# Shared-key attention: the softmax sums of a unit through memory, GpSimd scaling the results, no transposes of the results

**Profile.** The page is one execution under the profiler, slowest core; times in us unless marked ns, Lnnn a source line. Parts: engine busy times, 40 slices in busy tenths (PEclk is TensorE's granted clock), DMA queues, the critical chain, the costliest instruction groups (busy, mean ns, idle before and its releaser), DMA issues. The chain is left out here.

```text
span 4889.4 us, 74839 instructions
## 1 busy us (share of the span) xinstructions
PE 4336.1 (89%) x27888; PEld 2741.4 (56%) x27888; DVE 2996.7 (61%) x4451; ACT 2392.3 (49%) x3721; POOL 2015.5 (41%) x1795
## 2 busy tenths in 40 slices
PE   8998799987998699986998799999999688898987
PEld 7887444435886444435887577777777532333332
DVE  2113477744555577744553588888888568677772
ACT  2112377762322377762222588888888432333222
POOL 2112577764443577764443320101000266566662
PEclk9999799998999899998999899999999897998988
DMA  5442433312222433312222311112010310111111
GB/s 213 162 151 108 131 93 105 104 37 98 93 91 68 126 102 105 97 44 93 92 94 74 125 37 44 35 33 62 26 32 26 117 43 26 35 54 42 61 35 52
DMA packets 214446, 387.10 MB, mean 79 GB/s; under 512 B 34704, under 2 KB 78608, under 8 KB 206896
## 3 DMA queue, kind: packets, MB, share of 16 engines
q1 hardware_dynamic: 214064, 381.88, 24.4%
HBM read 278.99 MB, written 102.76 MB: 78 GB/s over the span
## 5 line engine op out<-in xcount | busy, mean ns | idle before, releaser
L740 DVE CUSTOM_DVE_ANT_0 at_unused<-at_score,at_mask 128x1024 f32<-128x1024 f32 x512 | 606.7, 1215 | 293.4 <-PE at_score L566 236.3
L721 ACT ACTIVATE at_probs_t<-at_flat,at_key_bias 128x512 f32<-128x512 f32 x1024 | 648.3, 684 | 266.8 <-PE at_flat L584 252.8
L652 POOL TENSOR_TENSOR at_pair<-at_probs_t 128x512 f32<-128x512 f32 x512 | 641.4, 1285 | 163.0 <-ACT at_probs_t L721 152.2
L1077 DVE CUSTOM_DVE_ANT_0 at_probs<-at_score,at_mask 128x1024 f32<-128x1024 f32 x512 | 617.3, 1220 | 108.5 <-PE at_score L917 82.3
L932 PE MATMUL at_half<-at_ident,at_probs 128*128 128x128 f32 x4096 | 569.4, 283 | 58.3 <-issue 44.0
L1036 ACT ACTIVATE at_probs<-at_probs,at_low 128x1024 f32<-128x1024 f32 x512 | 594.2, 1161 | 0.2 <-DVE at_low L1077 0.2
L932 PEld LDWEIGHTS at_half<-at_ident,at_probs 128*128 128x128 f32 x4096 | 453.4, 144 | 186.2 <-DVE at_probs_t L1067 93.7
L584 PE MATMUL at_flat<-at_q_st,at_k_st 128*128 128x512 f32 x1024 | 423.2, 454 | 31.3 <-ACT at_probs_t L721 17.9
L2298 POOL TENSOR_TENSOR mix_y<-mix_r_t,mix_state 128x512 f32<-128x512 f32 x256 | 328.1, 1286 | 248.2 <-DVE mix_state L2465 199.2
L1032 ACT COPY at_probs_t<-at_half 128x512 f32<-128x512 f32 x608 | 347.8, 589 | 166.5 <-PE at_half L932 159.6
L584 PEld LDWEIGHTS at_flat<-at_q_st,at_k_st 128*128 128x128 f32 x1024 | 173.3, 188 | 380.6 <-ACT at_probs_t L721 225.9
(11 more groups left out here) (298 smaller groups left out, 8420.4 us busy)
## 6 DMA issues: line engine op xcount, KB each, us to landing
at_k_st<-spill_k SPq DMA_DIRECT2D x384, 128.0 KB, 2.6
at_q_st<-spill_q SPq DMA_DIRECT2D x576, 64.0 KB, 2.3
ff_w_fc<-in_w_fc SPq DMA_DIRECT2D x128, 256.0 KB, 2.7
ff_w_pr<-in_w_pr SPq DMA_DIRECT2D x128, 256.0 KB, 3.0
mix_w_big<-in_m_big SPq DMA_DIRECT2D x31, 1024.0 KB, 4.8
spill_k<-kv_k_hi SPq DMA_DIRECT2D x72, 256.0 KB, 2.0
spill_k<-kv_k_lo SPq DMA_DIRECT2D x72, 256.0 KB, 2.3
spill_v<-kv_v_st SPq DMA_DIRECT2D x72, 256.0 KB, 2.0
```

The source lines that it names most:

```text
L652: last = pool.tensor_tensor(pair[(4 * n + kp) % 3][:, j, :], probs_t[2 * kp % 4][:, j, :], probs_t[(2 * kp + 1) % 4][:, j, :], ALU.add)
L721: act.activation(probs_t[k % 4][:, j, :], flat[j % 2][:, :], ACT.Exp, bias=key_bias[:, col:col + 1], scale=-1.0).then_inc(s_exp, 1)
L740: dve.tensor_tensor_reduce(out=unused[t % 2][:, :], in0=buffer(n, t)[:, :], in1=mask[b % 2][:, :], scale=1.0, scalar=3.0e38, op0=ALU.add, ...
L1077: dve.tensor_tensor_reduce(out=probs[t % RING][:, :], in0=score[:, t % 2, :], in1=mask[b % 2][:, t // HPG, :], scale=1.0, scalar=3.0e38, o ...
```

**Starting point.**

| what | value |
|---|---|
| time of the profiled execution | 4891.4 us |
| span of its trace | 4889.4 us |
| TensorE busy | 4336.1 us (89%) |
| VectorE busy | 2996.7 us (61%) |
| ScalarE busy | 2392.3 us (49%) |
| GpSimd busy | 2015.5 us (41%) |
| in the stretch 3060 to 3460 us, inside the shared-key attention: TensorE, VectorE, ScalarE, GpSimd | 375.91, 334.80, 337.26, 38.07 us of 400 |
| granted TensorE clock in that stretch | 0.98 |
| GpSimd, one product of 128x512 | 1290 ns |

**Reference program.**

```python
scores = jnp.einsum('bkgld,bksd->bkgls', q, k) * scale
scores = scores + encoder_attention_mask[:, :, None, :, :]
attn = jax.nn.softmax(scores, axis=-1)
out = jnp.einsum('bkgls,bksd->bkgld', attn, v)
out = out.transpose(0, 3, 1, 2, 4).reshape(b, l, H)
out = out @ Wo + bo
```

**Patch.** The transposes, the multiplication in VectorE and the biased copy in ScalarE go. For each unit SyncE now stores the four rows of sums to memory, loads them back spread over 128 partitions of 16 numbers, lets VectorE invert them at slot 6, stores the inverses and loads each row back to 32 partitions at once. GpSimd multiplies `out_u` with them and adds the bias; it does so at the head of its next loop step but one. ScalarE waits for that product before it writes `out_u` again. The loads of `raw` move ahead of the stores of `o_t`.

```diff
@@ sync
-                sp.wait_ge(s_ot, n)
-                m = n - 1
-                mb, mg = divmod(m, G)
-                for j in range(HPG):
-                    sp.dma_start(spill["o"][mb, mg // 2, 64 * (mg % 2) + R * j:64 * (mg % 2) + R * j + R], o_t[m % 2][32 * j:32 * j + R, :]).then_inc(s_st[m % 2], 16)
                 if n < FT:
                     load_raw(n)
                 if 2 * G + FT > n >= 2 * G:
                     load_raw(n - 2 * G + FT)
+                m = n - 1
+                sp.wait_ge(s_ou, n)
+                sp.dma_start(spill["z"][0], out_u[R:P:32, :]).then_inc(s_zout, 16)
+                sp.wait_ge(s_zout, 16 * n)
+                sp.dma_start(sums[:, :], spill["z"][0].rearrange("j (p c) -> (j p) c", p=32)).then_inc(s_zin, 16)
+                sp.wait_ge(s_rec, n)
+                sp.dma_start(spill["z"][1].rearrange("j (p c) -> (j p) c", p=32), inverse[:, :]).then_inc(s_rout, 16)
+                sp.wait_ge(s_rout, 16 * n)
+                for j in range(HPG):
+                    sp.dma_start(rec[32 * j:32 * j + 32, :], spill["z"][1, j:j + 1, :].to_broadcast((32, T))).then_inc(s_rin, 16)
+                sp.wait_ge(s_ot, n)
+                mb, mg = divmod(m, G)
+                for j in range(HPG):
+                    sp.dma_start(spill["o"][mb, mg // 2, 64 * (mg % 2) + R * j:64 * (mg % 2) + R * j + R], o_t[m % 2][32 * j:32 * j + R, :]).then_inc(s_st[m % 2], 16)
@@ tensor
-            def out_token_major(n):
-                pe.wait_ge(s_ou, n + 1)
-                for qt in range(QT):
-                    last = pe.transpose(turn[:, qt * P:qt * P + P], out_u[:, qt * P:qt * P + P], ident[:, :])
-                last.then_inc(s_n1, 1)
-
-            def out_feature_major(n):
-                pe.wait_ge(s_on, n + 1)
-                for qt in range(QT):
-                    last = pe.transpose(turn[:, qt * P:qt * P + P], out_n[:, qt, :], ident[:, :])
-                last.then_inc(s_n2, 1)
...
-                        if e == 0 and h == 5 and not first:
-                            out_token_major(n - 1)
-                        if e == 0 and h == 7 and not first:
-                            out_feature_major(n - 1)
@@ gpsimd
+            def finish(m):
+                if m == 0:
+                    pool.wait_ge(s_const, 32)
+                pool.wait_ge(s_rin, 16 * HPG * (m + 1))
+                if m:
+                    pool.wait_ge(s_ot, m)
+                pool.tensor_tensor(out_n[:, :], out_u[:, :], rec[:, :], ALU.mult).then_inc(s_on, 1)
+                pool.wait_ge(s_on, m + 1)
+                if m >= 2:
+                    pool.wait_ge(s_st[m % 2], 16 * HPG * (m // 2))
+                pool.tensor_scalar(o_t[m % 2][:, :], out_n[:, :], v_bias[:, m % G:m % G + 1], None, ALU.add).then_inc(s_ot, 1)
+
             for n in range(UNITS):
...
+                if n >= 2:
+                    finish(n - 2)
...
+            finish(UNITS - 2)
+            finish(UNITS - 1)
@@ scalar
                     if h == 4 and n >= 1:
                         act.wait_ge(s_av, QT * n)
+                        if n >= 2:
+                            act.wait_ge(s_on, n - 1)
                         act.copy(out_u[:, :], head_out[:, :]).then_inc(s_ou, 1)
...
-                    if h == 7 and n >= 1:
-                        m = n - 1
-                        act.wait_ge(s_n2, n)
-                        if m >= 2:
-                            act.wait_ge(s_st[m % 2], 16 * HPG * (m // 2))
-                        act.activation(o_t[m % 2][:, :], turn[:, :], ACT.Identity, bias=v_bias[:, m % G:m % G + 1]).then_inc(s_ot, 1)
@@ vector
-                    if h == 5 and n >= 1:
-                        dve.wait_ge(s_n1, n)
-                        by_head = turn[:, :].rearrange("p (q j d) -> p q j d", q=QT, j=HPG)
-                        dve.reciprocal(rec[:, :, :, :], by_head[:, :, :, R:R + 1]).then_inc(s_rec, 1)
-                        dve.wait_ge(s_rec, n)
-                        dve.tensor_tensor(out_n[:, :, :].rearrange("p q (j d) -> p q j d", j=HPG), by_head,
-                                          rec[:, :, :, :].to_broadcast((P, QT, HPG, 32)), ALU.mult).then_inc(s_on, 1)
+                    if h == 6 and n >= 1:
+                        dve.wait_ge(s_zin, 16 * n)
+                        dve.reciprocal(inverse[:, :], sums[:, :]).then_inc(s_rec, 1)
```

More of the change, by code:

```diff
@@ L801, in attend_shared @@
         head_out = ctx.enter_context(nc.psum_tensor(f"{name}_head_out", [P, 512], F32))
-        turn = ctx.enter_context(nc.psum_tensor(f"{name}_turn", [P, 512], F32))
         ident = sb("ident", [P, P])
@@ L810, in attend_shared @@
         out_u = sb("out_u", [P, T])
-        out_n = sb("out_n", [P, QT, P])
+        out_n = sb("out_n", [P, T])
         o_t = [sb(f"o_t{i}", [P, T]) for i in range(2)]
         low = [sb(f"low{i}", [P, TILES]) for i in range(2)]
-        rec = sb("rec", [P, QT, HPG, 1])
+        sums = sb("sums", [P, T // 32])
+        inverse = sb("inverse", [P, T // 32])
+        rec = sb("rec", [P, T])
         mask = [sb(f"mask{i}", [P, QT, S]) for i in range(2)]
@@ L829, in attend_shared @@
         s_av, s_ou = sem("heads_summed"), sem("out_copied")
-        s_n1, s_rec, s_on, s_n2, s_ot = (sem(x) for x in ("out_token_major", "rec_ready", "out_normalised", "out_feature_major", "o_t_ready"))
+        s_zout, s_zin, s_rec, s_rout, s_rin = (sem(x) for x in ("sums_stored", "sums_spread", "sums_inverted", "inverse_stored", "inverse_loaded"))
+        s_on, s_ot = sem("out_normalised"), sem("o_t_ready")
         s_st = [sem(f"out_stored{i}") for i in range(2)]
@@ L2475, in network @@
 def network(nc, x, out, dram, mix):
-    spill = {what: nc.dram_tensor(f"spill_{what}", shape, F32).ap() for what, shape in (
+    spill = {what: nc.dram_tensor(f"spill_{what}", shape, F32).ap() for what, shape in (("z", (2, HPG, T)),
         ("k", (2, B, 4, 2, P, S)), ("v", (2, B, KT, P, D)), ("k2", (B, 2, P, S)), ("v2", (B, KT, P, P)),
```

**Effect.** Run time stayed within half a per cent, down by 0.49%.

The changed kernel took 4867.69 us, the median of 5 runs (4866.99 to 4872.98), against 4888.9 us before (5 runs, 4885.88 to 4895.2). The ratio is 0.9951, with a 95% interval of 0.9939 to 0.9963: 21.2 us less. Run once more on another occasion it took 4872.21 us beside 4899.52 us for the kernel before, a ratio of 0.994 (0.9924 to 0.9957).

What follows compares the result with a forecast made beforehand. The prediction took TensorE to set the pace, its score matmuls starting slot by slot, with VectorE and ScalarE close behind. Saving 40 us in the units and paying 10 at the end gave 4889 - 40 + 10 = 4859 us, range 4845 to 4880.

Steps and rivals of the forecast that it cites:

- 0.8 us from the first transposes and the division: TensorE's two slots holding the first transposes and VectorE's division: 8.34 us against 7.52 without, about 0.8 us less a unit.
- 0.4 us from the second transposes and ScalarE's biased copy: Last slot of a unit: 0.4 us less without these two, taken as half of the first pair by analogy.
- The round trip fits: Sums through memory to VectorE's reciprocal: two transfers of 2.5 us each, 5 together, fit in some 10 us.
- The rival: 64-byte transfers take 6 us or more; VectorE, then TensorE, stand 2.5 us a unit: 4939 us; slower by over 0.2%: 0.10.
- 10 us at the end: Last copy to last store's issue goes from 5.0 to about 15 us, adding 10 us to the path.
- some 40 us in all: Whole loop: 1.2 to 1.4 us saved a unit, over 31 units some 40 us.

**Why the prediction was right.**

It said 4859 us between 4845 and 4880; the kernel took 4867.7. It counted in TensorE's slots: the stage has 32 units, and TensorE works each off in eight slots, numbered 0 to 7. The main cause of the gain is what the prediction named: the work that left slots 5 to 7 (four transposes in slot 5, VectorE's division behind them, four more transposes in slot 7, ScalarE's biased copy behind those) had made TensorE's slots longer, directly or through VectorE; only the copy had cost nothing. An undisturbed unit fell from 31.35 to 30.15 us, the sum of its eight slots; with TensorE's loop written out in both kernels 31 units gained 36.5 us.

- *0.8 us from the first transposes and the division.* The size holds: slots 5 and 6 fell from 8.35 to 7.52 us. But the two were not two gains. With the division alone put back these slots took 8.35 us again; with the transposes alone put back 7.88. VectorE's 0.94 us set the length: without transposes TensorE waited 0.8 us behind it in a unit, with them 0.4, so the four transposes had run in time in which TensorE would have waited anyway. Taking the transposes out of slot 5 and leaving the division would have given nothing in these two slots.
- *0.4 us from the second transposes and ScalarE's biased copy.* The size holds, 4.16 to 3.80 us, but it had been put at half of the first pair by analogy, and that it came out is partly luck: it is the transposes alone. Put back with the first group they restored 4.16 us, while the copy put back alone left 3.80 and the kernel at 4868.6 us.
- *The round trip fits.* The sums now go to memory and back before VectorE inverts them, and 5 us had been allowed for these two transfers, of some 10 us that there are. They needed 1.70 us until the load could be issued and 1.8 us until it landed, about 3.5 us. VectorE reached the reciprocal 3359.93 - 3349.73 = 10.2 us after the store was issued. In the loop VectorE waited nowhere for the sums, only at the end of the stage, where it had been idle for 7.96 us. The rival, 2.5 us of standstill in each unit, needed transfers of 6 us or more.
- *10 us at the end.* The next stage needs the last unit's result, so the chain through memory stands on the path once. The direction holds; it was 7.9 us. From the last copy to the last store's issue about 15 us had been allowed, and it took 13.2, against 5.0 before.
- *The step that was left out.* The sum took the gain of an undisturbed unit for every unit, some 40 us in all, and from the first copy of `out_u` to the last the trace gained 30.8. TensorE's loop runs over pairs of units, and at each of its 14 returns to its start TensorE stands still. There slot 7 lasted 7.64 us on average before as well as after, though it is 0.36 us shorter elsewhere: taking the second transposes out gained nothing there. Most of it came back as pause, which grew from 3.16 to 3.39 us on average (41.1 / 13 and 44.1 / 13); with the transposes put back it was 3.18 (41.3 / 13). With what the slot behind it lost, the 14 returns went from 63.0 to 68.9 us, and so 36.5 us became 30.8. A hint had been in reach: the prediction had divided the loop's time by its units and found 33.1 us each, where eight undisturbed slots add up to 31.35.

The granted clock (first to last us, length, busy time of PE, PEld, DVE, ACT and POOL with their instructions, PEclk, DMA share, GB/s) shows what a return leaves behind; the changed kernel ahead of one, just behind it and later, and below these the starts of slot 7, of the first work behind the pause, of slot 0 and of slot 1:

```profile
3385.00:3393.00 8.00, 8.00 (x127) 6.13 (x131) 7.29 (x15) 7.40 (x10) 0.00 (x0) 1.00 0.06 9
3397.00:3401.50 4.50, 4.50 (x40) 3.35 (x42) 3.39 (x5) 2.42 (x4) 3.68 (x4) 0.63 0.03 7
3405.00:3413.00 8.00, 7.99 (x132) 6.13 (x128) 7.13 (x14) 7.47 (x11) 6.43 (x1) 1.00 0.30 71
```

```profile
3390.73 0.30 PEld L930 LDWEIGHTS at_score<-at_k_st,at_q_st 64*128 64x128 f32 x4 [0.17 <-issue]
...
3396.79 0.86 PEld L945 LDWEIGHTS at_half<-at_ident,at_probs 128*128 128x128 f32 x8 [3.57 <-issue]
3397.82 0.30 PEld L930 LDWEIGHTS at_score<-at_k_st,at_q_st 64*128 64x128 f32 x4 [0.17 <-issue]
...
3403.08 0.30 PEld L930 LDWEIGHTS at_score<-at_k_st,at_q_st 64*128 64x128 f32 x4 [0.17 <-issue]
```

TensorE had loaded no weights for 3.57 us; then the granted clock was 0.63 over 4.5 us, a mixture of its two levels, 1.2 and 2.4 GHz, and slot 0 lasted 5.26 us instead of 3.80. The other returns say the same: behind all 84 in the six traces with the loop, a slot 0 with a granted clock of 1.00 lasted 3.79 to 3.89 us, and one with 0.61 to 0.87 lasted 4.29 to 5.78. So a return costs a pause and often a slow restart.

The Trainium skill, "Runtime: NRT & Kernel Launch", section "Instruction fetch mechanics", says that a taken branch whose target is not among the instructions held forces a fetch from memory before the engine goes on. The traces agree: the pauses are marked "issue", not a wait for another engine, and with the loop written out the two kernels took 4806.4 and 4832.4 us. The DMA packets of the changed kernel's trace agree too: at each of the 14 returns one packet of 16 KB on the instruction queue q8 starts 0.2 to 1.1 us after TensorE stopped, takes 0.9 to 1.6 us, and TensorE goes on 1.6 to 1.8 us after its end; in the whole kernel that queue has 255 packets with the loop and 222 with it written out.

What adds up: 30.8 us less in the units and 7.9 more at the end make 22.9 us, against 21.2 between the medians and 27.3 in the second timing. The spans of the two traces differ by 18.3, since the changed kernel reached this stage later (first copy of `out_u` at 2796.4 against 2791.6 us). The six traces of kernels that hold the change have that copy at 2792.5 to 2796.4, the two without it at 2791.0 and 2791.6, with the same work up to there; whether that is more than scatter is not settled. The loads of `raw`, which moved ahead of the stores of `o_t`, were not tried by themselves; slots 0 to 4 kept their 3.72 to 3.80 us.

Not settled is why a return costs each kernel a different sum, 57.8 us with the transposes put back and 77.0 with the division. Part of it is how often the slot behind a return is lengthened, 7 times of 14 in the one and 14 in the other; what decides that was not tried.

**What to carry to other kernels.**

When several engines' work leaves one slot, their costs there need not add: find the engine that set the slot's length, by asking who waited for whom, before you price the parts. A result that is needed only a unit later can go through memory and a slow engine without holding up the loop while its chain is shorter than the unit, as it was here with some 17 us against 30; what the new chain is longer by than the old one comes back once, where the stage ends. And multiply a saving only by the units that are like the one you measured: where a loop returns, or another pause stands, the saving can vanish into it.

**What the runs showed of the hardware.**

A return of TensorE's loop cost 4.1 to 5.5 us (57.8 to 77.0 us for 14 of them, by the variant), and writing it out was worth more than the whole change: the changed kernel fell to 4806.4 us, from 4867.7 and 4872.2 in its two timings.

Transfers of 8 KB in pieces of 64 bytes landed in 1.4 us (the store) and 1.8 us (the load), about as long as the 32 KB store with its 1.7 us. The Trainium skill, "SBUF — State Buffer", section "The DMA setup-cost knee", gives about 2 us for a small transfer whatever its size; these rows agree in that size hardly shows, and lie a little below.

GpSimd worked 90 us more without slowing VectorE's masking: that step took 1220 ns on average in both traces, and 1220 ns also in the 42 cases in which it ran for 0.3 us or more beside one of the new products or additions.
